# Two graph layers: choosing one of four products per edge by the two bits of its type

### What is the reference?

```python
h = jnp.maximum(_layernorm(x), 0.0)                 # x: 50000 x 64 fp32
x = x + L0(h, W0, src, dst, type)                   # 50000 edges, 16 types
h = jnp.maximum(_layernorm(x), 0.0)
x = x + L1(h, src, dst, type, V1, comp, bias, loop)

# L0: msg[e] = h[src[e]] @ W0[type[e]];  out = segment_sum(msg, dst)
# L1: W = einsum('rb,bio->rio', comp, V1); msg[e] = (h @ W[type[e]])[src[e]]
#     out = relu(segment_sum(msg, dst) + bias + h @ loop)
```

### Which lines change?

The two lower bits of the type are kept as two masks `bit[..., 0]` and `bit[..., 1]` in the place of four. ScalarE copies the products of values 0 and 2 (low bit 0) to a `msg` of twice the size. One predicated copy from PSUM overwrites both with the products of values 1 and 3 where the low bit is set; a second one, within SBUF, overwrites the first of the pair with the second where the high bit is set. In the first layer the second copy stands between the one-hots of tiles 1 and 2, and none behind those of tiles 2 and 3.

```diff
-        msg = sb("msg", [P, 2, T, D])
+        msg = sb("msg", [P, 2, T, 2, D])
...
+        def by_bit(products, low):
+            return products[:].rearrange("p t (b two) d -> p t b two d", two=2)[:, :, :, low]
...  products(s), on TensorE
-                        pe.wait_ge(L.chosen, s.count(each=B - 1, ago=2))
+                        pe.wait_ge(L.chosen, s.count(each=BITS, ago=2))
...  windows(s), on TensorE
-                            parts = high(msg[:, s.u % 2, t]), high(rest[:, s.u % 2, t]), low[:, s.u % 2, t]
+                            parts = high(msg[:, s.u % 2, t, 0]), high(rest[:, s.u % 2, t]), low[:, s.u % 2, t]
...  first(s), on ScalarE
-                    act.activation(msg[:, s.u % 2], ps_y[s.u % 2][:, :, 0], ACT.Copy).then_inc(L.first_done, 1)
+                    act.activation(msg[:, s.u % 2], by_bit(ps_y[s.u % 2], 0), ACT.Copy).then_inc(L.first_done, 1)
...  choose(s, b), on VectorE
-                    if b == 1:
+                    if b == 0:
                         dve.wait_ge(L.first_done, s.count())
                         dve.wait_ge(L.sel_in[s.u], s.uses(16))
                         dve.sem_inc(held["dve"], 1)
-                    elif layer == 1:
-
-                        dve.wait_ge(L.chosen, s.count(each=B - 1) - (B - b))
-                        dve.sem_inc(held["dve"], 1)
-                    dve.copy_predicated(msg[:, i], sel[:, s.u, :, b:b + 1].broadcast_to([P, T, D]),
-                                        ps_y[i][:, :, b]).then_inc(L.chosen, 1)
+                        dve.copy_predicated(msg[:, i], sel[:, s.u, :, 0:1].unsqueeze(3).broadcast_to([P, T, 2, D]),
+                                            by_bit(ps_y[i], 1)).then_inc(L.chosen, 1)
+                    else:
+                        if layer == 1:
+                            dve.wait_ge(L.chosen, s.count(each=BITS) - 1)
+                            dve.sem_inc(held["dve"], 1)
+                        dve.copy_predicated(msg[:, i, :, 0], sel[:, s.u, :, 1:2].broadcast_to([P, T, D]),
+                                            msg[:, i, :, 1]).then_inc(L.chosen, 1)
...  one_hot(s, t), on VectorE
-                    if t % 2:
-
-                        dve.wait_ge(L.chosen, s.count(each=B - 1) - (1 - t // 2) - 1)
+                    if t == 1:
+
+                        dve.wait_ge(L.chosen, s.count(each=BITS) - 1)
...  step(s, after), on VectorE
                     if lm:
-                        choose(picked, 1)
+                        choose(picked, 0)
...
                         if layer == 0:
                             one_hot(picked, 0)
                             one_hot(picked, 1)
-                        choose(picked, 2)
+                        choose(picked, 1)
...
                         if layer == 0:
                             one_hot(picked, 2)
                             one_hot(picked, 3)
-                        choose(picked, 3)
```

More of the change, by code:

```diff
@@ L12 @@
 A, B = 4, 4
+BITS = 2
 WIN = 4
@@ L188, in two_layer_rgcn @@
         type_r = sb("type_r", [P, EP], I32)
-        type_a = sb("type_a", [P, EP], I32)
         mask_r = sb("mask_r", [P, A, EP], BF16)
@@ L192, in two_layer_rgcn @@
         type_b = sb("type_b", [P, ET], I32)
-        is_b = sb("is_b", [P, ET, B], U8)
+        bit = sb("bit", [P, ET, BITS], U8)
         w0 = sb("w0", [P, 2, B, D])
@@ L210, in two_layer_rgcn @@
         mask = sb("mask", [P, RING, 2, T * P], BF16)
-        sel = sb("sel", [P, RING, T, B], U8)
+        sel = sb("sel", [P, RING, T, BITS], U8)
         rows = sb("rows", [P, RING, T, D])
@@ L238, in two_layer_rgcn @@
         off_f = dense[0:1, 3, 0:ET]
+        type_a = dense[:, 2, 0:EP].bitcast(I32)
         square_of_x1 = rows[:].rearrange("p (i r) t d -> p i (r t d)", i=2)
@@ L263, in two_layer_rgcn @@
         ident_made = sem("ident_made")
-        is_b_made = sem("is_b_made")
+        bit_made = sem("bit_made")
         src_h_made = sem("src_h_made")
@@ L491, in step @@
                         if c.fixed and c.n == 0 and layer == 0:
-                            sp.wait_ge(is_b_made, B)
+                            sp.wait_ge(bit_made, BITS)
                         if c.had(RING):
-                            sp.wait_ge(L.chosen, c.count(each=B - 1, ago=RING))
+                            sp.wait_ge(L.chosen, c.count(each=BITS, ago=RING))
                             sp.sem_inc(held["sp"], 1)
-                        sp.dma_start(sel[:, c.u], is_b[:, bass.ds(c.n * T, T)]).then_inc(L.sel_in[c.u], 16)
+                        sp.dma_start(sel[:, c.u], bit[:, bass.ds(c.n * T, T)]).then_inc(L.sel_in[c.u], 16)
                     if layer == 1:
@@ L876, in _ @@
             dve.wait_ge(edges_in, 32)
-            done(dve.tensor_scalar(type_b[:], type_c[:], B - 1, None, ALU.bitwise_and))
-            for b in range(B):
-                dve.tensor_scalar(is_b[:, :, b], type_b[:], float(b), None, ALU.is_equal).then_inc(is_b_made, 1)
+            for b in range(BITS):
+                if b:
+                    dve.wait_ge(bit_made, b)
+                done(dve.tensor_scalar(type_b[:], type_c[:], 1 << b, None, ALU.bitwise_and))
+                dve.tensor_scalar(bit[:, :, b], type_b[:], float(1 << b), None, ALU.is_equal).then_inc(bit_made, 1)
             dve.memset(pass_no[:], 0.0).then_inc(layers[0].start, 1)
@@ L1009, in choose @@
                         dve.sem_inc(held["dve"], 1)
-                    elif layer == 1:
-                        dve.wait_ge(L.chosen, s.count(each=B - 1) - (B - b))
-                        dve.sem_inc(held["dve"], 1)
-                    dve.copy_predicated(msg[:, i], sel[:, s.u, :, b:b + 1].broadcast_to([P, T, D]),
-                                        ps_y[i][:, :, b]).then_inc(L.chosen, 1)
+                        dve.copy_predicated(msg[:, i], sel[:, s.u, :, 0:1].unsqueeze(3).broadcast_to([P, T, 2, D]),
[6 more added lines that the diff above has]
+                                            msg[:, i, :, 1]).then_inc(L.chosen, 1)
                 def split_rest(s):
                     i = s.u % 2
-                    dve.wait_ge(L.chosen, s.count(each=B - 1))
-                    dve.tensor_tensor(rest[:, i], msg[:, i], high(msg[:, i]), ALU.subtract).then_inc(L.rest_done, 1)
+                    dve.wait_ge(L.chosen, s.count(each=BITS))
+                    dve.tensor_tensor(rest[:, i], msg[:, i, :, 0], high(msg[:, i, :, 0]), ALU.subtract).then_inc(L.rest_done, 1)
                 def split_low(s):
```

### What did one profiled run look like?

How to read it: one execution, slowest core, us unless ns; L and a number is a source line. 1 busy time by engine, 2 the same in 40 slices (tenths; PEclk the granted TensorE clock), 3 DMA queues, 4 the chain that set the end, 5 groups by cost and what they waited for, 6 DMA issues and landing times. The chain is left out here.

```text
span 1225.9 us, 41816 instructions
## 1 busy us (share of the span) xinstructions
PE 1101.2 (90%) x11073; PEld 956.6 (78%) x11085; DVE 1111.4 (91%) x3119; ACT 977.3 (80%) x3138; POOL 837.7 (68%) x914
## 2 busy tenths in 40 slices
PE   0899999999999999995888599999999999999994
PEld 0778888888888888884777488888888888888883
DVE  5999999999999999998999588887888999999996
ACT  4789999988888888871888377776778888889994
POOL 6777777776676676631777677777777777777750
PEclk9999999999999999997999799999999999999997
DMA  5444444444444444420666433354445555555765
GB/s 128 95 102 104 102 102 103 102 107 90 101 91 100 99 94 102 89 63 10 253 245 256 131 80 81 81 131 114 103 107 122 130 131 130 126 132 141 172 152 137
DMA packets 264806, 145.27 MB, mean 119 GB/s; under 512 B 181938, under 2 KB 233266, under 8 KB 264725
## 3 DMA queue, kind: packets, MB, share of 16 engines
q1 hardware_dynamic: 229748, 116.19, 34.0%
q0 software_dynamic: 25088, 25.74, 12.6%
q10 hardware_dynamic: 9888, 2.41, 0.9%
HBM read 104.55 MB, written 38.89 MB: 117 GB/s over the span
## 5 line engine op out<-in xcount | busy, mean ns | idle before, releaser
L629 PE MATMUL ps_y<-w,masked 128*128 128x256 f32 x3136 | 726.8, 385 | 17.3 <-DVE msg L1014 15.6
L629 PEld LDWEIGHTS ps_y<-w,masked 128*128 128x128 f32 x3136 | 585.2, 192 | 113.9 <-DVE msg L1014 40.9
L568 POOL DMA_INDIRECT rows<-in_x,idx x376 | 358.0, 952 | 145.2 <-issue 128.7
L568 POOL DMA_INDIRECT rows<-h_dram,idx x376 | 365.7, 973 | 114.6 <-issue 110.7
L1055 DVE TENSOR_TENSOR acc<-ps_w,acc 128x128 f32 (+2 forms) x784 | 265.3, 338 | 29.8 <-PE ps_w L645 7.3
L1014 DVE COPY_PREDICATED msg<-sel,ps_y 128x256 f32<-128x256 uint8 x588 | 258.9, 440 | 27.9 <-DVE msg L1014 10.9
L999 DVE TENSOR_TENSOR masked<-ps_t,mask 128x512 f32<-128x512 f32 x392 | 268.2, 685 | 17.7 <-PE ps_t L618 14.4
L645 PE MATMUL ps_w<-msg,hot 128*128 128x64 bf16 x2176 | 215.0, 193 | 7.3 <-DVE acc L1055 7.3
L645 PE MATMUL ps_w<-low,hot 128*128 128x64 bf16 x2176 | 214.8, 193 | 0.0
L645 PE MATMUL ps_w<-rest,hot 128*128 128x64 bf16 x2176 | 214.8, 193 | 0.0
L645 PEld LDWEIGHTS ps_w<-rest,hot 128*128 128x128 bf16 x2176 | 195.3, 98 | 22.7
(11 more groups left out here) (111 smaller groups left out, 1072.4 us busy)
## 6 DMA issues: line engine op xcount, KB each, us to landing
mask<-mask_dram SPq DMA_DIRECT2D x392, 128.0 KB
x_dram<-acc SPq DMA_DIRECT2D x49, 256.0 KB, 2.0
h_dram<-shown SPq DMA_DIRECT2D x49, 256.0 KB, 2.0
acc<-in_x SPq DMA_DIRECT2D x97, 128.0 KB
dense<-x_dram SPq DMA_DIRECT2D x42, 256.0 KB
out<-dense SPq DMA_DIRECT2D x42, 256.0 KB
rows<-in_x,idx POOLq DMA_INDIRECT x376
rows<-h_dram,idx POOLq DMA_INDIRECT x376
```

Source lines behind the costliest of these rows:

```text
L568: nc.gpsimd.indirect_dma_start(out=rows[:, s.u, t], out_offset=None, in_=table, in_offset=bass.IndirectOffsetOnAxis(ap=at, axis=0),).then_ ...
L629: mm = pe.matmul(ps_y[s.u % 2][:, t].rearrange("e b o -> e (b o)"), masked[:, s.u % 2, p, t * P:t * P + P], weights(p), start=(p == 0), st ...
```

### What were the times without the change?

| what | value |
|---|---|
| time, median of 3 runs | 1229.04 us (1228.8 to 1231.23) |
| the profiled execution, its own time | 1227.66 us |
| its span | 1225.9 us |
| mean granted clock of TensorE | 0.977 |
| busy: TensorE, VectorE | 1101.2 us (90%), 1111.4 us (91%) |
| busy: ScalarE, GpSimd | 977.3 us (80%), 837.7 us (68%) |
| gathers of the first layer (L568): number, busy, idle by issue | 376, 358.0 us, 128.7 us |
| gathers of the second layer (L568): number, busy, idle by issue | 376, 365.7 us, 110.7 us |
| ScalarE in the first layer, 100 to 500 us, waiting for VectorE's `shift` | 29.9 us |

### What did the forecast say?

The prediction took TensorE's idle time to bound the first layer's gain, with gathers limiting its first stretch, and TensorE to bind the second layer: 1229 - 9 + 1 = 1221 us, range 1209 to 1236.

### What happened to the run time?

New time over old: 0.9843, so faster.

The changed kernel takes 1211.01 us (median of 4 runs, 1209.02 to 1212.64) against 1228.92 us before: ratio 0.9843, 95% interval 0.9827 to 0.9858. It is 17.9 us faster. The forecast was 1221 us, and the time lies 2 us above the lower end of the range.

The account below looks back on a forecast made before the run.

Parts of the forecast that it names:

- The direction and the prices of the operations: Each step: faster (chance 0.62); pair copy 0.70 us, SBUF copy 0.42, VectorE saves 0.2, ScalarE adds 0.2 to 0.25.
- TensorE's idle time there bounds the gain: First layer: the gain cannot exceed TensorE's idle time, 6.5 us from 50 to 250 and 6.9 from 250 to 450; 9 counted.
- TensorE's wait for the product banks: First layer: TensorE waits 11.8 us in 400 for the selection; the product banks were to come free earlier.
- 1.29 us a gather: First layer, 50 to 250 us: GpSimd's gathers take 1.29 us each, so this stretch gives back 1 or 2 us at most.
- The way to the other side: ScalarE hands its extra 0.2 us on in half of all 196 steps, ending at 1243 us; chance of slower 0.19.
- The second layer: Near its end TensorE never waits for the selection, so nothing is won; ScalarE takes on 4 us, priced at 1 us lost.

### Why was the prediction wrong?

**The direction and the prices of the operations held.** The forecast put the one predicated copy of two products at 0.70 us, the copy within SBUF at 0.42 us and ScalarE's growth at 0.2 to 0.25 us; they are 0.724, 0.445 and 0.213 us (375 to 588 ns). It counted 0.2 us of VectorE's time a step as saved. VectorE's piece from its first copy to the split of `msg` shortened by 0.18 to 0.20 us in the first 80 steps, of which 0.15 is busy time and the rest is an order in which nothing waits right behind the last copy.

**The step that failed: "TensorE's idle time there bounds the gain", with 9 us counted for the first layer.** The first layer gave 17.5 us. The forecast took TensorE's busy time for work that could not shrink. These are the stretches of the first layer from step 0 to 40, 40 to 80 and 80 to 97, before and then after (from:to, length, PE, PEld, DVE, ACT, POOL, PEclk, DMA):

```profile
41.00:249.50 208.50, 200.54 (x1737) 168.13 (x1736) 202.63 (x684) 188.97 (x922) 153.94 (x162) 0.99 0.45 102
249.50:467.42 217.92, 210.52 (x2229) 180.39 (x2228) 214.38 (x681) 189.11 (x920) 152.17 (x161) 1.00 0.43 98
467.42:564.08 96.66, 93.28 (x1135) 80.98 (x1133) 94.69 (x284) 69.06 (x329) 44.81 (x48) 1.00 0.32 71
```

```profile
40.66:245.11 204.45, 194.31 (x1739) 169.25 (x1738) 195.60 (x645) 195.29 (x922) 153.54 (x160) 0.98 0.47 104
245.11:454.03 208.92, 206.37 (x2230) 181.86 (x2229) 206.74 (x639) 197.21 (x920) 159.86 (x162) 1.00 0.45 102
454.03:546.60 92.57, 91.64 (x1132) 81.18 (x1130) 91.23 (x266) 72.57 (x329) 47.28 (x49) 1.00 0.35 75
```

TensorE's busy time for the same matmuls fell from 504.3 to 492.3 us, 12.0 of the 17.1 us by which these stretches shortened; its idle time fell by 5.1. So a part of what counted as busy was not work that the matmuls needed, and from step 40 on, where 10.8 us were idle, 13.1 were won. The page Perfetto Trace Analysis of the Trainium skill says in its section Identifying the Most-Contended Engine that matmul busy time is no good measure of how close TensorE is to its limit. By that rule the bound would not have been drawn, and these traces agree.

The bound was also added up too low. TensorE was idle 18.7 us in these three stretches, and the forecast counted 9: 1 or 2 us for the first, held down by the gathers, the 6.9 us idle from 250 to 450 us, and so at most about 1 us for the rest of the layer, for which it showed no row. The last 17 steps alone gave 4.1 us.

**What set the time was VectorE from step 40 of the first layer on.** There 13.1 of the 17.5 us were won, 0.23 us a step. VectorE was busy 309.1 of 314.6 us in the kernel before and 298.0 of 301.5 after, so 11.1 of the 13.1 us are busy time that it no longer has. With one instruction of 0.16 us from start to start added to VectorE in each step of the first layer, the changed kernel went from 1211.0 to 1224.2 us, and lost 10 us of it after step 40, 0.18 us a step. TensorE's wait for the product banks is the rival. With the copies of the kernel before moved ahead in the order so that the banks came free earlier, TensorE's wait of 11.8 us in 400 was gone and the kernel took 1229.6 us against 1230.5. That order also left VectorE idle 0.14 us a step behind its register load, so the total alone does not price the wait; the part of VectorE's step in which a wait for TensorE shows became 0.05 us shorter, there as in the changed kernel. That leaves the wait at most a fifth of the 0.23 us.

**The gathers were priced too high.** The forecast read 1.29 us a gather, from busy time and issue gaps, and so took the first 40 steps, at 5.16 us each, as bound by them, for 1 or 2 us of gain. Those gaps held stalls. In the changed kernel the gathers run like this, on the timeline at 201 us (start us, us, idle before):

```profile
201.45 0.94 POOL L574 DMA_INDIRECT rows<-in_x,idx  x1 [0.30 <-issue]
202.69 0.94 POOL L574 DMA_INDIRECT rows<-in_x,idx  x1 [0.30 <-issue]
```

That is 1.25 us, four of which are 5.0 us, and the step came down from 5.18 to 5.02 us: 4.4 us were won in 40 steps. The added instruction of 0.16 us on VectorE cost only 0.06 us a step there, which fits gathers that now bind most of the time; no run changed the gathers themselves, so what bound these steps before is not shown.

**The way to the other side did not come about.** ScalarE's extra time was to be handed on through its round trip with VectorE, to 1243 us. (That figure does not follow from its own terms: 0.2 us in 98 steps are 20 us, which makes 1249.) With ScalarE's copy widened alone the kernel took 1231.5 us against 1229.9. ScalarE had waited 29.9 us in 400 for VectorE's `shift` and waited 15.2 then.

**The second layer** was to lose 1 us. With the old choice put back in that layer alone the kernel took 1210.7 us, against 1211.0. In the traces the steps of that layer took 501.3 to 505.8 us in four kernels with the new choice there and 498.9 to 502.0 in four with three copies, one of which had ScalarE's wide copy too (500.8). So a loss of some 3 us is likely, and neither its size nor its cause is shown.

### What carries over to other kernels?

Where two engines are both over 96% busy, ask which one's busy time can shrink when the other gets faster. Here TensorE's shrank by 12 us for the same matmuls, and neither its busy nor its idle time said what a saving on VectorE was worth: 0.2 us a step gave 13 us in 57 steps, while an order that took TensorE's wait away and cost VectorE a little gave about 1. Add up the limiting engine's step from start to start, with the waits on its own results, and take a floor (a gather's price) from an undisturbed stretch of the timeline, not from the mean over a layer. When an instruction is moved, look at what it had covered: here a register load, worth 27 us.

### What did the runs show of the hardware?

- A predicated copy of 128x256 fp32 takes 440 ns from PSUM and 445 ns from SBUF; 128x512 from PSUM takes 724 ns. Keeping the second choice within SBUF saved nothing on the copy itself. Both kernels copy as many elements in a step; the saving is that two copies of 440 ns became one of 724.
- A wait on one's own result costs VectorE about 0.1 us if it stands right behind a copy of 0.44 us: 0.33 us from the start of the copy to the next start without it (0.38 to 0.43 where a register load lies between), 0.46 with it. The page VectorE: DVE Perf Modes of the Trainium skill, section The DRAIN you can't avoid, reports a chain of eight copies for which the semaphores between them cost nothing extra. In these traces the wait does cost, and the measurement decides for this kernel.
- VectorE's load of four offsets into registers left the engine idle 0.31 us behind two short one-hots, 0.15 us behind a predicated copy of 0.45 us that had itself waited for another copy, and next to nothing (0.01 us in the mean) behind a copy that had not. With the load moved from the first place to one behind a copy of 0.72 us the kernel went from 1250.1 to 1222.8 us.
